# Two transformer layers on one core: tokens kept in the residual, down weights turned by group, and a new order of norms, branch and tail in the first layer

### Which function is being tuned?

```python
def layer_0_and_1(x):                       # x: (2, 1024, 512)
    xn = layernorm(x)
    x = x + L0_attn(xn) + L0_ffn(xn)
    xn = layernorm(x)
    return x + L1_attn(xn) + L1_ffn(xn)     # 16-head causal attention; gated FFN with 2:4 sparse hidden

def L0_attn(x):                             # rank 8
    xn = layernorm(x) * gamma + beta
    u = xn @ W_in + b_in
    h = scan(u, sigmoid(decay_logit))       # h[t] = decay * h[t-1] + u[t]
    x = x + h @ W_out + b_out + xn * D_skip
    xn2 = layernorm(x) * gamma + beta
    return x + relu(xn2 @ W_down + b_down) @ W_up + b_up

def L0_ffn(x):                              # hidden width 2048
    hidden = silu(x @ W1.T) * (x @ W3.T)
    return fwht(hidden) @ W2.T              # fwht: orthonormal Walsh-Hadamard over 2048
```

### What does the change do?

`layer_zero` no longer writes the normed tokens over `res` and no longer stores them to DRAM: ACT writes them to `n1`, tiles that lie over buffers that come into use later, `res` keeps x, and the branch's tokens are loaded from x and normed on ACT (`tok_norm`). The first rotation works on 16 slices of contiguous rows, in units before 0 and 0; the second is done for one group at a time (`turn_down`), in units 1, 5, 9 and 13, from tiles of the half-turned weights in the `raw` ring, with ACT and DVE splitting the result. The order of the square roots, norms, copies and rests on ACT and DVE in the head changes; in the branch the token work and the split of the stack move ahead; at the end the norms of quarters 0 and 1 go into the last two units.

```diff
-            def rotate(which, s, h):
-                n = 2 * turn_number(which, s, h)
...
+            def rotate(s, h):
                 if h == 0:
-                    pe.wait_ge((slice_in if which == 1 else half_in)[s], 16)
+                    pe.wait_ge(slice_in[s], 16)
                 for i in range(2):
...
+                    n = SR * s + 2 * h + i
+                    if n >= 2:
+                        pe.wait_ge(rot_copied, n - 1)
+                    pe.matmul(p_out[:, i], turn_w[:, 0], rot[s][:, 2 * h + i], start=True, stop=True).then_inc(rot_done, 1)
+
+            def turn_down(g, c):
+                k = d_item(g, c)
+                landed(pe, k)
+                if c >= 2:
+                    pe.wait_ge(d_split, NC * g + c - 1)
+                elif g:
+                    pe.wait_ge(added, J * (TT * g - 1) + c + 3)
+                else:
+                    pe.wait_ge(rot_copied, NCH)
+                pe.matmul(p_out[:, c % 2], turn_w[:, 1], raw[:, k % RING], start=True, stop=True).then_inc(d_turned, 1)
...
+        def halves_before(u, c, j):
+
+            n = 2 * c + j + 1
+            return [divmod(n, 2)] if u == 0 and 2 <= n < 2 * SL else []
+
+        def downs_before(u, c, j):
+
+            return [(u // TT, c - 1 + j)] if u % TT == 1 and c in (1, 3) else []
...
-            def store_n1(q):
-                sp.wait_ge(n1_done, Q * q + Q)
-                sp.dma_start(n1t[:, Q * q:Q * q + Q], res[:, Q * q:Q * q + Q]).then_inc(n1_out[q], 16)
-
-            def reload_x(q):
-
-                sp.wait_ge(n1_out[q], 16)
-                sp.wait_ge(turned, KD * q + KD)
-                sp.dma_start(res[:, Q * q:Q * q + Q], xt[:, Q * q:Q * q + Q]).then_inc(x_again[q], 16)
...
-                sp.dma_start(tok[:, i % 2], n1t[:, i]).then_inc(tok_in[i % 2], 16)
+                sp.dma_start(tok[:, i % 2], xt[:, i]).then_inc(tok_in[i % 2], 16)
...
             load_x(1)
-            for s in range(1, SL):
-                load_slice(s)
+            load_slice(1)
+            load_raw(3)
+            load_slice(2)
+            load_x(2)
             store_half(0)
-            load_raw(3)
-            load_x(2)
-            load_half(0)
             load_raw(4)
+            load_slice(3)
+            load_raw(5)
             load_x(3)
-            load_raw(5)
-            store_n1(0)
...
+            for s in range(1, SL):
+                store_half(s)
+            for s in range(SL):
+                sp.wait_ge(half_out[s], 16)
             for k in range(8, 8 + RING):
                 load_raw(k)
...
-                if u == 1 and c == 1:
+                if u == 0 and c == 3:
                     turn_side(2, 2 * j)
                     turn_side(2, 2 * j + 1)
-                for turn_of in turns_before(u, c, j):
-                    rotate(*turn_of)
-                if u == 2 and c == 0:
+                if u == 1 and c == 0:
                     turn_side(3, 2 * j)
                     turn_side(3, 2 * j + 1)
+                for half in halves_before(u, c, j):
+                    rotate(*half)
+                for down in downs_before(u, c, j):
+                    turn_down(*down)
...
-                if u == UNITS - 1 and c == 3:
-                    turn_last(0, 2 * j, p_side[:, 0])
-                    turn_last(0, 2 * j + 1, p_side[:, 1])
+                if u >= UNITS - 2 and c == 3:
+                    turn_last(u - UNITS + 2, 2 * j, p_side[:, 0])
+                    turn_last(u - UNITS + 2, 2 * j + 1, p_side[:, 1])
...
-            for k in range(KD):
-                turn_last(1, k, tail[k])
             for j in range(J):
                 output(UNITS - 1, j)
...
+            def tok_norm(i):
+                act.wait_ge(tok_in[i % 2], 16 * (i // 2 + 1))
+                act.activation(tok[:, i % 2], tok[:, i % 2], ACT.Identity, bias=neg1[:, i:i + 1],
+                               scale=inv1[:, i:i + 1]).then_inc(tok_normed, 1)
...
+            def down_round(g, c):
+                act.wait_ge(d_turned, NC * g + c + 1)
+                if g == 0:
+                    act.wait_ge(turned, 3 * KD)
+                act.activation(d_hi[:, c], p_out[:, c % 2], ACT.Copy, scale=ROOT).then_inc(d_round, 1)
...
             root(1, quarter(0))
-            norm(0, 0)
-            rot_copy(1, 0, 0)
-            rot_copy(1, 0, 1)
+            norm_first(0)
+            rot_copy(0, 0)
+            root(2, quarter(1))
             x_round_quarter(0, 0)
-            root(2, quarter(1))
-            norm(1, 0)
+            norm_first(1)
+            rot_copy(0, 1)
...
+                    if inside and not odd and c >= 2:
+                        tok_norm(Q * q + c - 2)
...
+                    if u >= UNITS - 2:
+                        q = u - UNITS + 2
+                        if c == 0:
+                            root(9 + q, quarter(q))
+                        if c == 1:
+                            norm_last(q)
+                        if c == 2:
+                            x_round_quarter(q, 1)
...
+            def down_rest(g, c):
+                dve.wait_ge(d_round, NC * g + c + 1)
+                if g == 0:
+                    dve.wait_ge(turned, 4 * KD)
+                dve.scalar_tensor_tensor(d_lo[:, c], p_out[:, c % 2], ROOT, d_hi[:, c].bitcast(F32), ALU.mult,
+                                         ALU.subtract).then_inc(d_split, 1)
...
-            rsqrt(1, quarter(0), mean_neg)
-            x_rest(0, 0)
+            rsqrt(1, quarter(0), mean_neg, inv1, neg1)
             first_moments(1)
             add_eps(quarter(1))
-            rsqrt(2, quarter(1), mean_neg)
+            rsqrt(2, quarter(1), mean_neg, inv1, neg1)
+            x_rest(0, 0)
+            first_moments(2)
...
+                    for down in downs_before(u, c, 0) + downs_before(u, c, 1):
+                        down_rest(*down)
+                    if inside and odd and c == 3:
+                        stack_hf_rest(q)
                     product(u, c)
...
+                    if inside and not odd and c == 2:
+                        weigh_tok(Q * q)
+                    if inside and not odd and c == 3:
+                        add_states(Q * q)
+                        weigh_tok(Q * q + 1)
...
-            last_moments(1)
-            rsqrt(10, quarter(1), mean_neg)
-            x_rest(1, 1)
             last_moments(2)
             rsqrt(11, quarter(2), mean_neg)
             for j in range(J):
                 add(UNITS - 1, j)
-            last_moments(3)
+                dve.wait_ge(added, J * (UNITS - 1) + j + 1)
+                dve.bn_stats(stats[:, 3 * Q + j], res[:, 3 * Q + j]).then_inc(step.up(), 1)
```

More of the change, by code:

```diff
@@ L346, in layer_zero @@
     SL = 4
-    SW = D // SL
+    SR = NCH // SL
     FIRST = 4
@@ L360, in layer_zero @@
         raw = sb("raw", [P, RING, FLAT])
+        n1_at = [0, nc.sbuf_base + 4 * NC * W, 0, 0]
         h_hi = sb("h_hi", [P, 2, NC, W], F32R)
         at = nc.sbuf_base
+        n1_at[0] = at + 4 * NC * W
         sb("hid_slab", [P, 2 * NC * W])
@@ L365, in layer_zero @@
         h_lo = nc.alloc_sbuf_tensor_at("h_lo", [P, 2, NC, W], F32R, offset=at)
+        n1_at[2] = nc.sbuf_base
         d_hi = sb("d_hi", [P, NC, D], F32R)
+        n1_at[3] = nc.sbuf_base
         d_lo = sb("d_lo", [P, NC, D], F32R)
+        n1 = [nc.alloc_sbuf_tensor_at(f"n1_{q}", [P, Q, D], F32, offset=n1_at[q]) for q in range(QUARTERS)]
         late = nc.sbuf_base
-        sb("late_slab", [P, 2 * NCH * SW])
-        homes = spare + [late, late + 4 * NCH * SW]
-        rot = [nc.alloc_sbuf_tensor_at(f"rot{i}", [P, NCH, SW], F32, offset=homes[i]) for i in range(SL)]
+        sb("late_slab", [P, 2 * SR * D])
+        homes = spare + [late, late + 4 * SR * D]
+        rot = [nc.alloc_sbuf_tensor_at(f"rot{i}", [P, SR, D], F32, offset=homes[i]) for i in range(SL)]
         skip = nc.alloc_sbuf_tensor_at("skip", [P, D], F32, offset=late)
@@ L383, in layer_zero @@
         inv2, neg3 = (sb(n, [P, NT]) for n in ("inv2", "neg3"))
+        inv1, neg1 = (sb(n, [P, NT]) for n in ("inv1", "neg1"))
         col = sb("col", [P, KD * (4 + 3 * R)])
@@ L411, in layer_zero @@
         x_in = [sem(f"x_in{q}") for q in range(QUARTERS)]
-        x_again = [sem(f"x_again{q}") for q in range(QUARTERS)]
         raw_in = [sem(f"raw_in{i}") for i in range(RING)]
@@ L415, in layer_zero @@
         half_out = [sem(f"half_out{s}") for s in range(SL)]
-        half_in = [sem(f"half_in{s}") for s in range(SL)]
-        n1_out = [sem(f"n1_out{q}") for q in range(QUARTERS)]
         tok_in = [sem(f"tok_in{i}") for i in range(2)]
-        rot_out = [sem(f"rot_out{s}") for s in range(SL)]
         res_out = [sem(f"res_out{q}") for q in range(QUARTERS)]
@@ L441, in gu_item, with landed @@
         def gu_item(g, c, j):
-            return max(0, 12 * g - 4) + 2 * c + j
+            return 12 * g + 2 * c + j
         def d_item(g, c):
[L445 to L456, removed]
+            return 12 * g + 8 + c
+        def landed(engine, k):
```

(210 more changed lines are left out.)

68 lines of the change are left out of this document (18 added, 50 removed).

### What did one profiled run look like?

One profiled execution on the slowest core, in us unless ns is written; L12 is line 12 of the kernel. 1 busy time (PEld: TensorE's weight loads), 2 busy tenths in 40 slices (PEclk: granted clock), 3 DMA queues, 4 the chain that ended last, 5 costly groups with the idle time before them and its releaser, 6 DMA issues. The chain is left out here.

```text
span 1868.1 us, 24728 instructions
## 1 busy us (share of the span) xinstructions
PE 1723.7 (92%) x8364; PEld 1381.7 (74%) x8364; DVE 1042.1 (56%) x1788; ACT 735.8 (39%) x1530; POOL 265.9 (14%) x224
## 2 busy tenths in 40 slices
PE   6899999999999769979999899958899999999997
PEld 4566877777788658867777777747678888888885
DVE  4221365454522443449999799956365647556554
ACT  4521211221111332239999899953221222212121
POOL 3000210310310021100000000018203203203200
PEclk9999999999999979989999999979899999999999
DMA  9830110110100017833444444335200001101011
GB/s 302 282 103 1 57 46 18 51 46 6 51 6 35 34 68 239 305 157 86 126 124 133 126 123 126 96 135 179 90 1 34 25 11 34 34 0 34 11 45 45
DMA packets 87689, 159.78 MB, mean 86 GB/s; under 512 B 8345, under 2 KB 39449, under 8 KB 85922
## 3 DMA queue, kind: packets, MB, share of 16 engines
q1 hardware_dynamic: 87586, 158.52, 26.7%
HBM read 105.01 MB, written 53.48 MB: 85 GB/s over the span
## 5 line engine op out<-in xcount | busy, mean ns | idle before, releaser
L1784 DVE TENSOR_TENSOR pt_lo<-p_turn,pt_hi 128x512 fp32r<-128x512 f32 (+3 forms) x384 | 201.2, 551 | 24.9 <-ACT pt_hi L1759 17.4
L1777 DVE TENSOR_REDUCE row_top<-p_score 128x1 f32<-128x128 f32 (+7 forms) x256 | 189.8, 751 | 21.1 <-PE p_score L1711 20.9
L1229 DVE TENSOR_TENSOR hid<-hid,p_up 128x512 f32<-128x512 f32 x64 | 44.0, 688 | 277.9 <-PE p_up L737 259.4
L1751 ACT ACTIVATE prob<-p_score,row_top 128x128 f32<-128x128 f32 (+7 forms) x256 | 189.6, 744 | 8.0 <-DVE row_top L1777 5.9
L1722 PE MATMUL p_turn<-ident,prob 128*128 128x128 f32 x1152 | 183.2, 278 | 3.9 <-DVE pt_lo L1784 3.6
L1759 ACT ACTIVATE pt_hi<-p_turn 128x512 fp32r<-128x512 f32 (+3 forms) x384 | 182.0, 493 | 12.0 <-PE p_turn L1722 8.2
L1737 PE MATMUL p_o<-pt_hi,v 128*128 128x512 f32 (+3 forms) x384 | 149.2, 396 | 3.8 <-ACT o_both L1767 3.1
L1722 PEld LDWEIGHTS p_turn<-ident,prob 128*128 128x128 f32 x1152 | 133.4, 143 | 17.7 <-DVE pt_lo L1784 4.4
L990 ACT ACTIVATE hid<-p_gate 128x512 f32<-128x512 f32 x64 | 38.2, 598 | 268.3 <-PE p_gate L737 268.3
L1709 PE MATMUL p_score<-stack 128*128 128x512 f32 (+3 forms) x384 | 129.6, 392 | 14.0 <-PEq L53 7.0
L294 DVE TENSOR_TENSOR ff_hid<-ff_hid,ff_p_up 128x512 f32<-128x512 f32 x64 | 43.9, 686 | 162.8 <-PE ff_p_up L183 160.9
(11 more groups left out here) (242 smaller groups left out, 3955.4 us busy)
## 6 DMA issues: line engine op xcount, KB each, us to landing
stack<-qk_parked SPq DMA_DIRECT2D x256, 128.0 KB, 3.7
qk_parked<-qk SPq DMA_DIRECT2D x16, 1024.0 KB, 3.9
raw<-in_wgu SPq DMA_DIRECT2D x32, 256.0 KB
v_parked<-v_out SPq DMA_DIRECT2D x16, 512.0 KB, 4.8
v<-v_parked SPq DMA_DIRECT2D x8, 1024.0 KB, 8.9
o_parked<-o_both SPq DMA_DIRECT2D x64, 128.0 KB
o<-o_parked SPq DMA_DIRECT2D x8, 1024.0 KB, 9.0
ff_raw_gu<-in_wgu SPq DMA_DIRECT2D x16, 512.0 KB, 3.7
```

The costliest lines, as they stand in the source:

```text
L1751: act.activation(prob[r // QB][:, h % 2, r % QB, 0:width_of(r)], p_score[:, r % 2, 0:width_of(r)], ACT.Exp, bias=top[:, r:r + 1], accum_ou ...
L1777: dve.tensor_reduce(top[:, r:r + 1], p_score[:, r % 2, 0:width_of(r)], AX_X, ALU.max, negate=True).then_inc(topped, 1)
L1784: dve.tensor_tensor(pt_lo[:, slot, c0:W], p_turn[:, (BL * h + j) % TB, c0:W], pt_hi[:, slot, c0:W].bitcast(F32), ALU.subtract).then_inc(sp ...
```

### How fast was the old version?

| what | value |
|---|---|
| time, median of 3 runs | 1874.76 us (1873.14 to 1876.06) |
| the profiled execution's own time | 1869.85 us |
| its span in the trace | 1868.1 us |
| PE busy | 1723.7 us (92%), 8364 matmuls |
| DVE busy | 1042.1 us (56%) |
| ACT busy | 735.8 us (39%) |
| POOL busy | 265.9 us (14%) |
| mean granted TensorE clock | 0.971 |
| DMA | 159.78 MB |

### What was expected?

The prediction took TensorE to bound the first layer, so that only its waits count; tail, middle and head summed as 1874.8 - 12 - 8 - 5 = 1849.8 us, forecast as 1850 us, range 1838 to 1866.

### What happened to the run time?

New time over old: 0.9756, so faster.

The changed kernel took 1829.85 us (median; 1824.83 to 1832.02), the kernel before 1875.10 us beside it: a ratio of 0.9756, 95% interval 0.9734 to 0.9778. The profiled execution of after took 1824.83 us, with a span of 1823.1 us.

The account below looks back on a forecast made before the run.

Parts of the forecast that it names:

- TensorE bounds the layer, and only its waits count: First layer: TensorE streams matmuls without a gap between waits, so the change pays only where it removes a TensorE wait.
- The tail gives 12 us: Layer's end: second quarter's norm moves into the last unit, last quarter's statistics go between the adds; -12 us.
- The middle gives 8 us: Low-rank branch: the stack's split, awaited 8.7 us, runs ahead of the product and token work is spread; -8 us.
- The head gives 5 us: Head: rotations' waits of 7.1 us on DVE and 7.1 on ACT, against +3 and +6 us; -5 us.
- The reason offered, fewer slices, stores and reloads: Head: second rotation stage skips 16 small slices with store, reload and store, and x isn't reloaded; within the -5 us.
- The matmul work stays, rotations included: TensorE's work is unchanged: 32 rotations before, 16 plus 16 after, and the same transposes.
- The way in which it would end slower: First two units: ACT and DVE hold back products, TensorE idles some 30 us more, giving 1880 us; slower had 0.05.

### Why the prediction had the sign right and the size wrong

The main cause of the 45 us: TensorE bounds the first layer, and the change takes waits of TensorE out of it. At three places TensorE waited for VectorE, which works in program order and had the piece that TensorE needed standing behind pieces that nobody needed yet; the change puts it in front. At a fourth, the layer's end, TensorE waited for a norm that began only behind the last unit's chunks. Tried alone in the kernel before, the three reorderings took off 16 us (split of the low-rank branch's stack ahead of the fourth product; ratio 0.9916), 8 us (that branch's token work spread over the unit; 0.9957) and 10 us (rests of the down weights ahead of the product, in the head; 0.9947); moving the norm of the second token quarter into the last unit, with the rest of the new tail, took off 14 us (0.9926). The first two with the tail made 35 us (0.9811), the whole change 45 us (0.9756). That the order also makes the head's gain in the changed kernel, where the second rotations are regrouped as well, is likely but not shown: the order was not undone there.

- *TensorE bounds the layer, and only its waits count.* Right in the main: the same 8364 matmuls, 11 us less busy, 45 us less span. What follows a wait counts too, as the middle shows.
- *The tail gives 12 us: 12.7 us between two outputs and 2 us in the last statistics, less 2 us of transposes.* Right: 13.6 us by the traces, 14 us alone, with an interval of 11 to 17. The gap between the two outputs went from 12.8 us (the forecast's 654.77 is the weight load; the matmul starts at 654.84) to 0.5, and the last wait on a norm from 8.7 to 5.5 us.
- *The middle gives 8 us.* This is the step that failed: its mechanism was right, and its term was sized at less than half. The traces give 19.1 us. It counted only the wait on the split of the low-rank branch's stack, 8.7 us in four. Each of these costs 2.4 us by the starts of the units in both traces, 9.6 in all, and some leave TensorE at its lower clock: behind the wait that ends at 420.0 us the granted clock of the next 5 us is 0.67, a mean of stretches at 2.4 and at 1.2 GHz; in the slower ones matmuls take 0.63 us where they took 0.39, and the unit ends 1.65 us later than its like. Two of four waits did so in the profiled run of before, three with the token work alone moved, all four with the tail alone and with the rests of the down weights alone moved, and none once the wait was gone. The Trainium skill, in "TensorE: Matmul & The Clock Gate", Part 1, says that "the default state is throttled, and activity releases the throttle". The trace agrees, in that the clock fell behind a pause of 2.2 us and came back under matmuls without a gap; behind two of the four pauses of that run it did not fall. The term also named the spreading of the token work and gave it no price, though the page of before has 5.7 us in which output tiles waited for VectorE's adds. That work was the cause: it stood in one block ahead of the adds, and spreading it alone gave 8 us.
- *The head gives 5 us: 14.2 us of waits between rotations go, less 3 for the first hidden matmul and 6 for queueing on ScalarE.* About half of what came: 9.9 us net by the traces. By TensorE's waits the sum was near: behind the first load they fell from 17.8 us to 11.3, that is by 6.5. Of the 14.2 the 7.1 on VectorE went and the 7.1 on ScalarE became 5.3, and another wait of 1.3 before a rotation went; the wait ahead of the first hidden matmul grew by 2.4 (it starts at 22.84 us, after 20.65 before), and those ahead of x's transposes by 1.3. What the term left out is the rest, 3.4 us. The clock may be some 2 us of it, an estimate from the granted clocks, 0.04 short of full over the first 133.8 us of before and 0.03 short over the first 113.0 us of after; what is left stays open. The reason offered, fewer slices, stores and reloads, is not what before lost: with all its transfers kept and only the rests of the down weights moved ahead of the product, the kernel before gained the same 10 us. The freed transfers matter in another way: with fifteen idle copies of 1 MB put into the changed kernel's queue TensorE waited 20.8 us for the half-turned weights, and 29 us were lost.
- *The matmul work stays, rotations included.* Right: 10.8 us left the head and came back in three parts of 3.6 us.
- *The way in which it would end slower, the first two units held back by the arrival of x and by the weights' round trip.* It didn't come: from the first product of unit 0 to that of unit 1 the kernel took 50.1 us before and 44.8 after, and from there to unit 2 53.8 and 36.3, of which 10.8 us were put off. It did come once the fifteen copies delayed that round trip, so the risk was well placed.

The three parts (9.9, 19.1, 13.6) make the 42.6 us by which the next phase starts earlier. The 2.4 us more that the span shows arose in code that did not change, and were not looked into.

### What carries over to other kernels?

For an engine that works in program order and isn't the bottleneck, list what the bottleneck waits for and ask, for each, what stands ahead of it in that engine's order and who needs that; a piece of 0.7 us, once in each of four units, moved past two others of its length was worth 16 us in 1873 here. Price every row of the waits that the change touches, small ones too, and add what the pause does to TensorE's clock. When a change mixes reorderings with fewer transfers, reorder alone first: it may carry the gain by itself.

### What did the runs show of the hardware that was not expected?

- A pause of 2.2 us of TensorE between long runs of matmuls at a granted clock of 1.00 was followed by 5 us at 0.67 in one unit and by no drop in another of the same kernel. Over four profiled kernels with four such pauses each, two, three, four and four of them had such a stretch behind them. Each cost about 1.6 us, three quarters of the wait itself.
- Full-precision float32 matmuls of 128x512 in the rotations cost TensorE 0.9 us each by the starts of the units in both traces (3.6 us for four), against 0.23 us between starts of the rounded ones.
- Transfers that nobody was waiting for still held a 256 KB load back: with seven copies of 1 MB issued just ahead of it, it took a median of 23.3 us to land, against 3.7 us for the same loads in the changed kernel.
